# First layer's mixing with VectorE alone at both ends, and the small weights, tables and masks loaded once in the setup

### Which function is being tuned?

```python
def _L0_attn_ref(x, Wq, bq, Wdown, bdown, Wup, bup, Wout, bout):
    q = x @ Wq + bq
    kv = (x @ Wdown + bdown) @ Wup + bup
    q = q.reshape(B, T, H, Dh)                    # H = 16, Dh = 8
    k, v = jnp.split(kv.reshape(B, T, H, 2 * Dh), 2, axis=-1)
    q, k = apply_rope(q), apply_rope(k)
    att = jnp.einsum('bthd,btgd->bthg', q, k) / jnp.sqrt(jnp.float32(Dh))
    att = jax.nn.softmax(att, axis=-1)
    out = jnp.einsum('bthg,btgd->bthd', att, v)
    return out.reshape(B, T, D) @ Wout + bout
...
xn = _layernorm(x, axis=-1)
x = x + _L0_attn_ref(xn, ...) + _L0_ffn_ref(xn, ...)      # top 2 of 8 experts
...                                                        # three more layers of the same form
```

### What does the change do?

Three things are done. In the first layer's joint block VectorE itself weighs tiles 0 to 3 and 13 to 15 (and rotates tiles 0 to 4 and 14 to 15); GpSimd weighs only tiles 4 to 12. The 40 expert blocks are spread over steps 4 to 12, four or five a step; normalisation, turning and output of a tile come one step later; GpSimd's fetches stand in one run behind its last weighing. Second, 20 small loads (router weights, tables, masks, some projection weights of all layers) are issued in the setup behind the input rows, into tiles that stay; their own loads in each block are gone, and every user waits for one count, `CONSTANTS`. The mixing weights are loaded during the first routing. Third, in the fourth layer's attention the wait for the mask and its negation come after the permuted copy and the first projections.

```diff
@@ setup
             sp.dma_start(g.x[:], A["x"].rearrange("(i p) d -> p i d", p=P)).then_inc(loaded, 16)
             sp.dma_start(g.ident[:], A["ident"]).then_inc(loaded, 16)
+            sp.dma_start(g.wr[0][:], A["L0_wr"]).then_inc(g.const, 16)
+            sp.dma_start(g.br[0][:], A["L0_br"]).then_inc(g.const, 16)
...
+            sp.dma_start(g.mask[:], A["L2_mask"]).then_inc(g.const, 16)
+            sp.dma_start(g.wh[:], A["L3_wh"]).then_inc(g.const, 16)
+            sp.dma_start(g.wkeys[:], A["L3_wkeys"]).then_inc(g.const, 16)
+            sp.dma_start(g.scale[:], A["L3_scale"]).then_inc(g.const, 16)
             sp.wait_ge(loaded, 32)
@@ head_mixing
-    wmp = s.sem("hm_weigh_product")
+    wmp = [s.sem(f"hm_weigh_product_{e}") for e in ("pool", "dve")]
+    def shared(t, a, b):
+        if t < a:
+            return 1, t + 1
+        if t < b:
+            return 0, t - a + 1
+        return 1, t - b + a + 1
+    weigher = lambda t: shared(t, first, late)
+    rotator = lambda t: shared(t, first + 1, late + 1)
-    def weigh(pool, t):
-        pool.wait_ge(expd, t + 1)
+    def weigh(engine, ops, t):
+        who, count = weigher(t)
+        engine.wait_ge(expd, t + 1)
         if t >= 2:
-            pool.wait_ge(summed, t - 1)
+            engine.wait_ge(summed, t - 1)
...
-        nc.gpsimd.tensor_tensor(weighed[:, t % 2]..., a, v, ALU.mult).then_inc(wmp, 1)
+        ops.tensor_tensor(weighed[:, t % 2]..., a, v, ALU.mult).then_inc(wmp[who], 1)
@@ project_qkv, route, switch_route, route_to_slots, state_scan: own loads gone
-            sp.dma_start(wqk[:], W["wqk"]).then_inc(loaded, 16)
...
-            pe.wait_ge(loaded, 64)
+            pe.wait_ge(g.const, CONSTANTS)
@@ dilated_attention, VectorE
-            dve.wait_ge(const, 16)
-            nc.vector.tensor_scalar(mask[:], mask[:], -1.0, None, ALU.mult).then_inc(negated, 1)
-            dve.wait_ge(negated, 1)
             nc.vector.tensor_copy(xr[:]..., g.xnT[:]...).then_inc(permuted, 1)
             for j in range(NPROJ):
                 if PROJ[j][0] == "k":
                     copy_projected(0, 0, j, j)
+            dve.wait_ge(const, 16)
+            nc.vector.tensor_scalar(mask[:], mask[:], -1.0, None, ALU.mult).then_inc(negated, 1)
+            dve.wait_ge(negated, 1)
@@ mix_and_experts
-    PLACES, BEGIN = 5, 1
+    PLACES, FIRST, LAST = 5, 4, 13
-        mix = head_mixing(nc, g, s, W, LATE)
+        mix = head_mixing(nc, g, s, mixing, FIRST, LAST)
-        blocks_at = lambda t, place: [n for n in [(t - BEGIN) * PLACES + place] if t >= BEGIN and n < blocks]
+        until = lambda t: blocks * (min(max(t, FIRST), LAST) - FIRST) // (LAST - FIRST)
+        blocks_at = lambda t, place: range(until(t), until(t + 1))[place:place + 1]
@@ mix_and_experts, GpSimd
-            mix.rotate(pool, 0)
             for n in range(MOVES):
...                                           # 32 indirect DMAs to dispatch, as before
-            fetched = 0
-            for t in range(TILES):
-                if t + 1 < TILES:
-                    mix.rotate(pool, t + 1)
+            for t in range(FIRST, LAST):
+                mix.rotate(pool, t + 1)
                 mix.weigh(pool, t)
-                if t > last_with_blocks:
-                    ...
-                    fetch(fetched, until)
-                    fetched = until
+            for e in range(2):
+                pool.wait_ge(ystored[e], 16 * QUADS // 2)
+            for n in range(MOVES):
+                ...                           # 32 indirect DMAs from results
@@ mix_and_experts, TensorE (ScalarE alike)
-            for t in range(TILES + 2):
-                if 2 <= t:
-                    mix.turn(pe, t - 2)
+            for t in range(TILES + 3):
+                if 3 <= t:
+                    mix.turn(pe, t - 3)
@@ mix_and_experts, VectorE
-            for t in range(TILES + 1):
+            for t in range(TILES + 2):
                 if t + 1 < TILES:
                     mix.add_bias(dve, t + 1)
                 for n in blocks_at(t, 0):
                     work(n)
+                if 2 <= t:
+                    mix.normalise(dve, t - 2)
                 if t < TILES:
                     mix.scores(dve, t)
...
-                if t:
+                if 1 <= t <= TILES:
                     mix.sum_weighed(dve, t - 1)
                 for n in blocks_at(t, 4):
                     work(n)
-                if t:
-                    mix.normalise(dve, t - 1)
+                if t < TILES:
+                    mix.weigh_vector(dve, t)
@@ layer0
+        mixing = mixing_weights(s, W)
         def load_weights(sp):
+            mixing.load(sp)
             for k, name in enumerate(("wg", "wu")):
```

More of the change, by code:

```diff
@@ L104, in _ @@
             sp.dma_start(g.ident[:], A["ident"]).then_inc(loaded, 16)
+            sp.dma_start(g.wr[0][:], A["L0_wr"]).then_inc(g.const, 16)
+            sp.dma_start(g.br[0][:], A["L0_br"]).then_inc(g.const, 16)
+            sp.dma_start(g.iota[:], A["L2_iota"]).then_inc(g.const, 16)
+            sp.dma_start(g.token[:], A["L1_token"]).then_inc(g.const, 16)
+            sp.dma_start(g.tri[:], A["L1_tri"]).then_inc(g.const, 16)
+            sp.dma_start(g.ones[:], A["L1_ones"]).then_inc(g.const, 16)
+            for e in range(0, 32, ES):
+                sp.dma_start(g.restart[:, e:e + ES, :], A["L1_restart"]).then_inc(g.const, 16)
+            sp.dma_start(g.wr[1][:], A["L1_wr"]).then_inc(g.const, 16)
+            sp.dma_start(g.wscan[:], A["L1_wo"]).then_inc(g.const, 16)
+            sp.dma_start(g.wr[2][:], A["L2_wr"]).then_inc(g.const, 16)
+            sp.dma_start(g.br[2][:], A["L2_br"]).then_inc(g.const, 16)
+            sp.dma_start(g.wqk[:], A["L2_wqk"]).then_inc(g.const, 16)
+            sp.dma_start(g.bqk[:], A["L2_bqk"]).then_inc(g.const, 16)
+            sp.dma_start(g.wv[:], A["L2_wv"]).then_inc(g.const, 16)
+            sp.dma_start(g.bv[:], A["L2_bv"]).then_inc(g.const, 16)
+            sp.dma_start(g.mask[:], A["L2_mask"]).then_inc(g.const, 16)
+            sp.dma_start(g.wh[:], A["L3_wh"]).then_inc(g.const, 16)
+            sp.dma_start(g.wkeys[:], A["L3_wkeys"]).then_inc(g.const, 16)
+            sp.dma_start(g.scale[:], A["L3_scale"]).then_inc(g.const, 16)
             sp.wait_ge(loaded, 32)
@@ L205, with mixing_weights, load, head_mixing @@
 HEADS, HD = 16, 8
-LATE = 10
-def head_mixing(nc, g, s, W, late):
+MIXING = ("wq", "wup", "wdown", "bdown", "bias", "cos", "sin", "wout", "bout")
+def mixing_weights(s, W):
+    m = Tensors()
+    shapes = ([P, 2, P], [32, 3, P], [P, 32], [32, 1], [P, 5, P], [P, T // P, HD], [P, T // P, HD], [P, P], [P, 1])
+    m.tiles = {n: s.sb(n, shape) for n, shape in zip(MIXING, shapes)}
+    m.loaded = s.sem("hm_loaded")
+    m.all_loaded = 16 * len(MIXING)
+    def load(sp):
+        for n, t in m.tiles.items():
+            sp.dma_start(t[:], W[n]).then_inc(m.loaded, 16)
+    m.load = load
+    return m
+def head_mixing(nc, g, s, weights, first, late):
     QB, KB, OB = 6, 7, 5
@@ L217, in head_mixing @@
     scale = float(HD) ** -0.5
[L218 to L226, removed]
+    wq, wup, wdown, bdown, bias, cos, sin, wout, bout = [weights.tiles[n] for n in MIXING]
+    loaded, ALL = weights.loaded, weights.all_loaded
     lat = s.sb("lat", [32, 2, P])
@@ L262, in head_mixing, with wait_weighed @@
     outc = s.sem("hm_out_copied")
[L263 to L269, removed]
+    def shared(t, a, b):
[6 more added lines that the diff above has]
+    rotator = lambda t: shared(t, first + 1, late + 1)
+    def wait_weighed(engine, t):
+        who, count = weigher(t)
+        engine.wait_ge(wmp[who], count)
     def heads(a):
@@ L327, in rotate, with weigh_pool, weigh_vector @@
         last.then_inc(partd[who], 1)
[L328 removed]
+        engine.wait_ge(partd[who], count)
         ops.tensor_tensor(qk[:, t % 2], rc[:, t % 2], rs[:, t % 2], ALU.add).then_inc(roped[who], 1)
     def rotate_pool(pool, t):
[L332 removed]
+        if t == first + 1:
             pool.wait_ge(loaded, ALL)
[L334 to L338 removed]
+        if rotator(t)[0] == 0:
+            rotate(pool, nc.gpsimd, t)
+    def weigh(engine, ops, t):
+        who, count = weigher(t)
+        engine.wait_ge(expd, t + 1)
         if t >= 2:
[L340 removed]
+            engine.wait_ge(summed, t - 1)
         a = prob[:, t % 2, :, None, :].to_broadcast([P, HEADS, HD, HEADS])
         v = proj[:, t % 3, 4, :].rearrange("p (g d) -> p d g", d=HD)[:, None, :, :].to_broadcast([P, HEADS, HD, HEADS])
[L343 removed]
+        ops.tensor_tensor(weighed[:, t % 2].rearrange("p h (d g) -> p h d g", g=HEADS), a, v, ALU.mult).then_inc(wmp[who], 1)
+    def weigh_pool(pool, t):
+        if weigher(t)[0] == 0:
+            weigh(pool, nc.gpsimd, t)
+    def weigh_vector(dve, t):
+        if weigher(t)[0] == 1:
+            weigh(dve, nc.vector, t)
     def add_bias(dve, t):
@@ L711, in _, with route @@
                 step(n, n < PART - 1)
```

(76 more changed lines are left out.)

158 lines of the change are left out of this document (54 added, 104 removed).

### Where does the old version spend its time?

How to read it: one execution, slowest core, us unless ns; L and a number is a source line. 1 busy time by engine, 2 the same in 40 slices (tenths; PEclk the granted TensorE clock), 3 DMA queues, 4 the chain that set the end, 5 groups by cost and what they waited for, 6 DMA issues and landing times. The chain is left out here.

```text
span 1956.3 us, 29869 instructions
## 1 busy us (share of the span) xinstructions
PE 1339.6 (68%) x9162; PEld 728.9 (37%) x9162; DVE 1219.1 (62%) x2838; ACT 772.6 (39%) x1810; POOL 533.0 (27%) x444
## 2 busy tenths in 40 slices
PE   2258773137776656634378697865999999998897
PEld 2035541022262212222122582223555555555443
DVE  4136679952239999975377356756666666666423
ACT  0024431001323323202488236861666665665232
POOL 0543346803007666536331003550000000000000
PEclk9999885558999989955689898887999999998899
DMA  4111000011162212064221452210111001000100
GB/s 163 50 47 34 22 17 14 25 46 44 52 211 86 75 65 74 22 222 123 56 51 21 119 139 54 57 34 37 28 26 26 19 17 26 22 18 23 39 1 21
DMA packets 106970, 108.92 MB, mean 56 GB/s; under 512 B 17351, under 2 KB 86887, under 8 KB 106151
## 3 DMA queue, kind: packets, MB, share of 16 engines
q1 hardware_dynamic: 99719, 93.21, 16.5%
q0 software_dynamic: 7168, 14.69, 2.7%
HBM read 67.87 MB, written 31.59 MB: 51 GB/s over the span
## 5 line engine op out<-in xcount | busy, mean ns | idle before, releaser
L694 DVE TENSOR_REDUCE negmax<-ps 128x1 f32<-128x1024 f32 (+7 forms) x256 | 184.1, 750 | 56.8 <-PE ps L612 29.4
L657 ACT ACTIVATE probs<-ps,negmax 128x1024 f32<-128x1024 f32 (+7 forms) x256 | 187.7, 740 | 42.2 <-DVE negmax L694 41.5
L1263 POOL TENSOR_TENSOR drive<-du,b_spread 128x1024 f32<-128x1024 f32 x64 | 150.4, 2355 | 175.5 <-DMA b_spread<-b_rows 108.4
L1771 ACT ACTIVATE probs<-masked,negmax 128x256 f32<-128x256 f32 (+1 forms) x256 | 143.9, 562 | 137.3 <-DVE negmax L1837 127.0
L612 PE MATMUL ps<-Q,K 128*128 128x512 bf16 (+3 forms) x384 | 119.2, 368 | 83.4 <-ACT probs L657 41.2
L1213 PE MATMUL ps<-read,ident 128*128 128x512 f32 x256 | 127.9, 623 | 49.1 <-DVE read L1289 49.0
L1285 DVE TENSOR_TENSOR_SCAN state<-ps,drive 128x1024 f32<-128x1024 f32 x64 | 146.3, 2286 | 5.9 <-POOL drive L1263 5.9
L1699 PE MATMUL ps<-ident,probs 128*128 128x128 f32 x640 | 122.9, 290 | 30.5 <-ACT farT L1779 30.0
L1248 ACT ACTIVATE ps<-delta,A 128x1024 f32<-128x1024 f32 x64 | 71.6, 1118 | 164.4 <-DVE state L1285 164.4
L770 POOL MEMSET combT<- 128x2048 bf16 x1 | 1.8, 1805 | 472.6 <-POOLq L1579 472.6
L1837 DVE CUSTOM_DVE_ANT_0 masked<-ps,mask 128x256 f32<-128x256 f32 (+1 forms) x256 | 122.1, 477 | 2.7 <-PE ps L1686 2.7
(11 more groups left out here) (315 smaller groups left out, 2856.8 us busy)
## 6 DMA issues: line engine op xcount, KB each, us to landing
b_spread<-b_rows SPq DMA_DIRECT2D x32, 512.0 KB, 3.5
dispatch<-zero_rows SPq DMA_DIRECT2D x17, 512.0 KB, 5.2
xb<-dispatch SPq DMA_DIRECT2D x34, 256.0 KB, 3.1
results<-yo SPq DMA_DIRECT2D x34, 256.0 KB, 2.4
w<-in_L_w SPq DMA_DIRECT2D x32, 256.0 KB, 3.8
VR<-V SPq DMA_DIRECT2D x256, 32.0 KB, 1.9
qk_parts<-parts SPq DMA_DIRECT2D x8, 384.0 KB, 2.8
Q<-qk_parts SPq DMA_DIRECT2D x48, 64.0 KB
```

Source lines behind the costliest of these rows:

```text
L657: nc.scalar.activation(probs[:, u % PR, jt * P:T], src, ACT.Exp, bias=negmax[:, u % PR:u % PR + 1], accum_out=total[:, u % PR:u % PR + 1]) ...
L694: nc.vector.tensor_reduce(negmax[:, u % PR:u % PR + 1], src, AX.X, ALU.max, negate=True).then_inc(mx, 1)
L1263: nc.gpsimd.tensor_tensor(drive[:, n % 2, k, :], t.du[:, k, b * T:(b + 1) * T], bsp[:, n % RING, :], ALU.mult).then_inc(drived, 1)
L1771: nc.scalar.activation(probs[qt % 2][h][:, 0:m], masked[h][:, 0:m], ACT.Exp, bias=negmax[:, u:u + 1], scale=-1.0, accum_out=total[:, u:u + ...
```

### What were the times without the change?

| | us |
|---|---|
| median of 3 runs | 1957.38 (1949.45 to 1957.6) |
| profiled execution, its own time | 1958.15 |
| span of the profile | 1956.3 |
| TensorE busy, matmuls | 1339.6 (68%) |
| VectorE busy | 1219.1 (62%) |
| ScalarE busy | 772.6 (39%) |
| GpSimd busy | 533.0 (27%) |
| mean granted TensorE clock | 0.872 of full |

### What happened to the run time?

Run time went down by 3.7%.

The kernel after took 1880.8 us (median of 4 runs, 1877.1 to 1884.8) beside 1953.5 us of the kernel before (4 runs, 1949.5 to 1957.6). The ratio is 0.963, with a 95% interval of 0.960 to 0.966: it is faster by about 73 us. The profiled execution took 1877.85 us, with a span of 1876.1 us.

What follows compares the result with a forecast made beforehand. The prediction had TensorE carry most of the expert blocks and GpSimd's fetches end the joint block. 1957.4 less 44 (joint block) less 24 (loads) is 1889 us; it predicted 1890 us, range 1871 to 1912.

Steps and rivals of the forecast that it cites:

- 44 us for the joint block: First layer's joint block: the weighted sums begin near 350 us instead of 394.84 us, 44 us sooner.
- VectorE does tiles 0 to 3 in its idle time, the blocks still begin near 112 us, and three tiles less remain: Joint block's head: four tiles at 13 us each fill VectorE's idle 39.15 us; three tiles remain behind the blocks instead of seven.
- TensorE carries most of the block steps; about 183 us with 9 tiles: Joint block's 40 expert blocks: about 179 us with 8 tiles becomes about 183 us with 9, VectorE having room.
- The row of the normalisation: Joint block, VectorE: the normalisation's mean falls from 2.83 us to about 0.3 us, no longer waiting for GpSimd's 5.38 us operation.
- A weighing on VectorE costs what the product of the same size does, 2.29 us: Joint block: a weighing on VectorE alone should cost 2.29 us, like the equally large product.
- The fetches become the end, with the sums near 350 us: Joint block's tail: 32 fetches in one run take about 50 us and end it; VectorE would end near 338 us.
- The loads give 24 us with their price in the setup: All layers: later stages stop waiting for small loads, some 24 us net of 5 us longer setup and longer first routing queue.
- Slower by a lower TensorE clock: Block stage: thinly fed TensorE gets the lower clock, matmuls take nearly twice as long, kernel near 2010 us; slower 0.02.

### Why was the prediction right, and where its account was wrong?

The forecast was 1890 us in 1871 to 1912 us, and 1880.8 us was measured. The total was right; the account of its larger half was not. Part of the nearness is luck: the forecast had 44 us for the joint block and 24 us for the loads, each part alone gave 38 and 23 us, and the whole change gave 12 us more than the two together.

**The main cause.** The first layer's joint block gives about 38 us: with its new order alone the kernel took 1913.4 us beside 1951.7 us, and the layer's stretch from its first statistics to the next layer's fell from 399.8 to 361.0 us. Two small moves give 35.3 of these 38.8 us with no weighing moved to VectorE. The first is the normalisation one step later. With that alone the kernel took 1928.3 us, and the stretch fell to 378.2 us. In the old place VectorE's normalisation, 0.3 us of work, was held for 2.83 us on average until GpSimd's weighing of 5.38 us ended. That this hold is a cause, and not only the new order of turning and output on the other engines, is shown by the old order with GpSimd's product in four shorter ones: the normalisation's mean fell to 1.22 us and the kernel took 14 us less. The second is the start of GpSimd's sends. With tile 0 rotated by VectorE as well, the sends no longer wait for the mixing weights, the expert blocks begin at 97.6 instead of 110.3 us, and the stretch falls by 13.7 us more, to 364.5 us (1918.9 us in all). These shares hold for the parts added in this order; the new order without the later normalisation was not run.

**"VectorE does tiles 0 to 3 in its idle time, the blocks still begin near 112 us, and three tiles less remain": the step that failed.** The 39.15 us were filled, to 3.14 us of idle, and three fewer tiles were left for VectorE behind the blocks. But the blocks began at 124.15 us, and the filled head gained nothing clear of noise: with the joint block's new order alone the kernel took 1913.4 us, and 1914.0 us with that order but for the filled head. The blocks began at 123.4 us in the first and at 99.6 us in the second. The four tiles didn't fit into the gap. A tile took VectorE 14.3 us and not 13 us, and the first expert block stands behind the fourth tile in the queues of both VectorE and TensorE. The timeline of the kernel with the new order alone shows it, from the last send on:

```profile
101.65 4.34 POOL L2306 DMA_INDIRECT dispatch<-xn,slot  x1 [0.31 <-issue]
107.34 2.03 SPq L2287 DMA_DIRECT2D xb<-dispatch  x4
...
115.64 3.83 DVE L359 TENSOR_TENSOR weighed<-prob,proj 128x2048 f32<-128x2048 f32 x1
119.38 0.42 DVE L374 TENSOR_TENSOR proj<-ps,bias 128x256 f32<-128x256 f32 x1
...
120.32 0.64 PE L293 MATMUL ps<-xnT,wdown 128*32 128x128 f32 x2 [9.25 <-DVE proj L375]
...
122.25 1.11 PE L2334 MATMUL ps<-ident,xb 128*128 128x128 f32 x4
```

The sends ended at 106.0 us, and the loads of the expert rows, issued from 107.34 us on, landed within 4.3 us of their issue. TensorE had nothing to do for 9.25 us and turned the rows only at 122.25 us, because the next tile's projection in front of them waited for VectorE's copy behind the fourth weighing. In the kernel after it is the same wait: TensorE is released by VectorE at 121.06 us and turns the first rows at 123.00 us. There the sends ended only at 115.13 us, and the rows landed at 119.2 us at the earliest.

The second thing that the step had at nothing is what VectorE's work does to the sends: VectorE's large products, with two inputs in SBUF, hold up GpSimd's indirect sends. In the kernel after, a send next to a weighing took 3.46 or 4.35 us instead of 0.97 us, and the 32 sends took 47.4 us instead of 32.2 us of GpSimd's time. Weighings and sends of the kernel after, from the timeline:

```profile
73.54 3.85 DVE L380 TENSOR_TENSOR weighed<-prob,proj 128x2048 f32<-128x2048 f32 x1 [0.48 <-ACT prob L341]
74.78 3.46 POOL L2251 DMA_INDIRECT dispatch<-xn,slot  x1 [0.30 <-issue]
...
87.69 3.83 DVE L380 TENSOR_TENSOR weighed<-prob,proj 128x2048 f32<-128x2048 f32 x1
88.02 4.35 POOL L2251 DMA_INDIRECT dispatch<-xn,slot  x1 [0.30 <-issue]
```

Both sends end within 1 us behind the weighing that ran with them. With the new order alone the sends ended 11.6 us later than without the filled head, but the blocks began 23.8 us later, so the hold of the sends doesn't explain the loss by itself. The shorter tail gives it back with 2.6 us over.

The page SBUF — State Buffer of the Trainium skill, section "Who interferes with whom", has a shared pair of ports as an exclusive lock between VectorE and GpSimd, for which a VectorE instruction with two SBUF inputs contends with a GpSimd instruction that reads SBUF. The trace agrees for the normalisation (3.23 us, until the product's end) and for the sums with one input, which ran through. The same section tells of a probe in which `tensor_tensor` did not stall a DMA of GpSimd, and infers why. For indirect DMAs the measurement here decides otherwise: an indirect send or fetch of 0.94 to 0.97 us took up to 4.46 us beside such an instruction.

**"TensorE carries most of the block steps; about 183 us with 9 tiles": wrong in its reading.** They took 173.5 us. TensorE was busy for 133 of 179 us before, which left room for another pacer: VectorE's queue, in which the eight normalisations of these steps were busy for 19.4 us, some 17 us of it the hold. The row of the normalisation was read as a saving that TensorE would swallow, where 19 us of the later normalisation's 21.6 us were gained just there. In the tail, where the saving was looked for, that move alone gained 1.5 us: with VectorE still rotating and GpSimd still weighing, the hold passed to the next instruction with two SBUF inputs, a rotation that took 2.5 to 3.3 us instead of 0.28 us.

**"A weighing on VectorE costs what the product of the same size does, 2.29 us": a mis-sized term.** It took 3.83 us, because the values are read with a step of 8 elements, 32 bytes. With the values read as they lie it took 2.28 us, and the kernel, which is no usable one without their transposition, 1866.7 us. At the head it is 6 us of the 12 us by which the blocks began later than forecast: with the cheap product they began at 118.1 us. The rest lies in waits of VectorE in the first tile and in TensorE's own work between the fourth tile and the first expert rows.

**"The fetches become the end, with the sums near 350 us": right in kind.** They end at 356.2 us, VectorE's last normalisation at 343.7 us, and the sums begin at 357.9 us. The run of 32 took 55 us where 50 us was forecast, as three of the fetches stood behind weighings of 3.83 us and three behind score products of 2.28 us. A fetch that isn't held follows the one before by 1.25 us, so by estimate 32 of them take 40 us and end near 341 us, before VectorE: the fetches are the end because VectorE's products hold them, which the forecast did not have. The timeline of the kernel after:

```profile
324.47 3.83 DVE L380 TENSOR_TENSOR weighed<-prob,proj 128x2048 f32<-128x2048 f32 x1
324.68 4.45 POOL L2263 DMA_INDIRECT back<-results,slot  x1 [0.30 <-issue]
```

**"The loads give 24 us with their price in the setup": right.** The loads' part alone, with the later wait for the fourth layer's mask, took 1928.7 us beside 1951.7 us, 23 us less. The forecast's own terms add up to 27.5 us, less 1 us lost before the mixing 26.5 us, and not to 24 us. In the profiled executions the second, third and fourth layer took 4.8, 12.3 and 13.0 us less, where the terms say 5.5, 13 and 9 us, and the blocks began 0.7 us later, where it says 1 us. The setup became 5.4 us longer, the forecast 5 us; the second layer's router starts 11.7 us after its statistics where it started after 17.3 us.

**Slower by a lower TensorE clock: did not come.** The granted clock of the block steps was 0.89 before and 0.91 after, both nearer to the upper level of 2.4 GHz.

**What isn't accounted for.** The two parts alone give 38 and 23 us, together 61 us, and the whole change 73 us. By the ratios, 0.981 times 0.988 is 0.969, against 0.963 measured, a difference a little larger than the intervals. In the profiled executions no gap is left: they are 52.0 and 28.9 us shorter, together 80.9 us, and the whole change 80.2 us. But they hold savings in code that the change leaves alone. With the new order alone the profiled third layer took 496.7 us after 505.0 us, at a granted clock of 0.83 after 0.80, though with all but the filled head it took 502.8 us. The fourth layer's attention, between the first and the last masked scores, took 450.5 us before and 443.7 us after. The windows of that stretch, before and then after, differ in the granted clock (columns: us, busy time and instructions of each engine, granted clock, DMA share, GB/s):

```profile
1371.00:1822.00 451.00, 421.06 (x5030) 256.43 (x5030) 301.84 (x1304) 276.02 (x856) 0.00 (x0) 0.98 0.09 22
```

```profile
1303.00:1747.00 444.00, 414.26 (x5046) 252.95 (x5030) 301.07 (x1300) 275.22 (x853) 0.00 (x0) 1.00 0.08 23
```

The same stretch took 450.5 us with the loads alone, 445.2 to 445.3 us in four kernels that changed only the joint block, and 446.7 us with GpSimd's product in four. Whether the changed first layer lets the clock stay up 900 us later was not tested, and one execution of each is thin: four of one kernel, that with the new order alone, lie between 1906.1 and 1921.5 us. So it stays open whether the 12 us are an effect at all. The forecast did not have such a term; with the two parts' 61 us alone the kernel would have come out at 1892 us (1953.5 less 61).

### What carries over to other kernels?

Before a gap is filled, ask what stands behind the filling in each queue. Here four tiles of 14.3 us were put before the expert blocks, whose rows were there before VectorE was done, and the blocks began 24 us later than without them. Nor is an engine's idle time beside a busy GpSimd free: VectorE's instructions with two SBUF inputs and GpSimd's products and indirect DMAs hold each other up for a whole instruction, so look in the rows for a small operation with a mean many times its size, and put it where the other engine doesn't run. A row that is busy too long in an in-order queue can pace a stage in which another engine looks loaded; trust neither shares nor idle times alone, and ask what stands behind it. Ask too what starts the other engine's long chain, whose length makes the gap: here a rotation of 2.5 us at its head, which waited for weights, gave 13.7 us of the layer's stretch, where the filled gap gave 2.6 us.

### What did the runs show of the hardware?

- VectorE's normalisation (128x128, two inputs in SBUF) took 0.29 us alone and 3.23 us beside GpSimd's product of 5.35 us, ending 0.15 us after it. With the product in four it took 0.80 us in four tiles of the tail, but 4.48 and 5.69 us in two, until all four had ended.
- It goes the other way too: an indirect DMA instruction of GpSimd of 0.94 us took 4.45 us when it started 0.2 us behind VectorE's product of 3.83 us, and 2.9 us beside one of 2.28 us. Beside VectorE's reductions of 2.29 us, with one input in SBUF, sends took 0.97 us as ever.
- A product of 2048 elements a partition with one input read in steps of 32 bytes took 3.83 us on VectorE and 5.41 us on GpSimd, with that input in a row 2.28 and 4.49 us. The page SBUF — State Buffer of the Trainium skill, section "Door 1", says that SBUF has lines of 16 bytes and that each access that crosses to a new line pays. The run agrees.
- Twenty small loads in a row in SyncE's queue were issued one every 0.47 us, 9.5 us in all, and moved the setup's end by 5.4 us.
